# Edge filter of a graph network: biases as bf16 products, a ScalarE copy, and VectorE's key chain in single steps

### Which function is being tuned?

```python
h = jnp.maximum(_layernorm(x, axis=-1), 0.0)
# inside _L1_gnn_ref, with x = h:
h = x @ W_in2f.T + b_in2f
Wij = shifted_softplus(f_ij @ W_f1.T + b_f1)
Wij = Wij @ W_f2.T + b_f2
Wij = Wij * rcut_ij[:, None]
x_ij = h[idx_j] * Wij
agg = jax.ops.segment_sum(x_ij, idx_i, num_segments=n_atoms)
...
```

### Which lines change?

Both row biases of the edge filter (`b_in2f`, `b_f2`) go into TensorE's sums: each bias is split once into three bf16 parts, and a product of three rows of ones with these parts starts the sum in PSUM. ScalarE copies the `hf` rows out of PSUM; the messages read the second product straight from PSUM. VectorE's key chain and moments are cut into single stages, each with its own semaphore, and other stages stand between them in the list. GpSimd issues each gather one round later (lag -1 for -2).

```diff
+            link(v.memset(k.ones3[:, :], 1.0))
+            link(v.tensor_copy(part[:, 0, :, :], whole))
+            link(v.tensor_tensor(rest3[:, 0, :, :], whole, part[:, 0, :, :], ALU.subtract))
...
+            link(v.scalar_tensor_tensor(k.bias3[:, :, :], part[:, 2, :, :], k.ident[0:3, 2:3], rest3[:, 1, :, :], ALU.mult, ALU.add))
...
             def keys(i, s):
                 if known(i, 2):
-                    sp.wait_ge(s_keys, i - 1)
+                    sp.wait_ge(s_matched, i - 1)
...
-            for r in range(-2, pairs + 11):
-                for lag, stage in ((11, scatter), (-2, gather)):
+            for r in range(-1, pairs + 11):
+                for lag, stage in ((11, scatter), (-1, gather)):
...
-                v.tensor_tensor(hf[:, s, :, :], bank(k.ps_b, s, PAIR).rearrange("p (q n) -> p q n", q=2),
-                                k.B["L1_gnn_b_in2f"].unsqueeze(1).to_broadcast([P, 2, D]), ALU.add).then_inc(s_hf, 1)
...
+            def match(i, s):
...
+                    v.tensor_scalar(same[:, s % 2, q, :], krow[:, s % 2, 0:PAIR], k.add_col[:, bass.ds(i * 2 + q, 1)], None, ALU.is_equal).then_inc(s_same, 1)
+
+            def count(i, s):
+                dve.wait_ge(s_same, 2 * (i + 1))
...
+            def pick(i, s):
+                dve.wait_ge(s_dup, 2 * (i + 1))
+                v.tensor_scalar(is_first[:, :], dup[:, 1:2], 0.0, None, ALU.is_equal).then_inc(s_is_first, 1)
+
+            def match_next(i, s):
+                dve.wait_ge(s_is_first, i + 1)
+                v.scalar_tensor_tensor(cross[:, s, :], krow[:, s % 2, PAIR:PAIR + P], k.add_col[:, bass.ds(i * 2 + 1, 1)], is_first[:, :].to_broadcast([P, P]),
+                                       ALU.is_equal, ALU.mult, accum_out=later[:, :]).then_inc(s_matched, 1)
+
+            def add_later(i, s):
+                dve.wait_ge(s_matched, i + 1)
+                v.tensor_tensor(dup[:, 1:2], dup[:, 1:2], later[:, :], ALU.add).then_inc(s_later, 1)
+
+            def turn_aside(i, s):
+                dve.wait_ge(s_later, i + 1)
+                v.scalar_tensor_tensor(tgt[:, :], dup[:, :], 1.0, aside[:, bass.ds(i * 2, 2)], ALU.min, ALU.mult).then_inc(s_target, 1)
+
+            def place(i, s):
+                dve.wait_ge(s_target, i + 1)
                 if known(i, 4):
                     for q in range(2):
                         dve.wait_ge(s_add[q], 16 * (i - 3))
                 v.tensor_tensor(sidx[:, s, :], tgt[:, :], k.add_col[:, bass.ds(i * 2, 2)], ALU.add).then_inc(s_keys, 1)
-                klink.end()
 
             def messages(i, s):
                 dve.wait_ge(s_second, i + 1)
-                v.tensor_tensor(pair(fw, s), bank(k.ps_c, s, 0).rearrange("p (q n) -> p q n", q=2),
-                                k.B["L1_gnn_b_f2"].unsqueeze(1).to_broadcast([P, 2, D]), ALU.add).then_inc(s_fw, 1)
-                dve.wait_ge(s_fw, i + 1)
+                dve.wait_ge(s_hf, i + 1)
                 for q in range(2):
-                    made = v.scalar_tensor_tensor(msg[:, s % 2, q, 0:D], fw[:, s % 2, q, :], k.weight_col[:, bass.ds(i * 2 + q, 1)], hf[:, s, q, :], ALU.mult, ALU.mult)
+                    made = v.scalar_tensor_tensor(msg[:, s % 2, q, 0:D], bank(k.ps_c, s, q * P, P), k.weight_col[:, bass.ds(i * 2 + q, 1)], hf[:, s, q, :], ALU.mult, ALU.mult)
                 made.then_inc(s_msg, 1)
...
-            every_round(dve, ((7, keys), (7, messages), (5, soften), (4, hidden), (1, scale), (0, moments_of)))
+            every_round(dve, ((8, place), (7, match), (7, messages), (7, count), (5, soften), (7, pick), (4, hidden), (7, match_next),
+                              (1, scale), (0, measure), (7, add_later), (0, moments_of), (7, turn_aside)))
...
             def soften(i, s):
                 act.wait_ge(s_first, i + 1)
                 act.wait_ge(s_z, i + 1)
-                act.wait_ge(s_hf, i + 1)
+                if known(i, 4):
+                    act.wait_ge(s_msg, i - 3)
+                sc.activation(hf[:, s, :, :], bank(k.ps_b, s, PAIR).rearrange("p (q n) -> p q n", q=2), ACT.Copy).then_inc(s_hf, 1)
...
                 t.matmul(bank(k.ps_b, s, 0), k.f1_t[:, :], rbf_t[:, s % 2, :], start=True, stop=True)
+                t.matmul(bank(k.ps_b, s, PAIR), k.ones3[:, :], k.B3["L1_gnn_b_in2f"].unsqueeze(1).to_broadcast([3, 2, D]),
+                         start=True, stop=False, skip_group_check=True)
                 for q in range(2):
-                    last = t.matmul(bank(k.ps_b, s, PAIR + q * P, P), h_t[:, s % 2, q * P:(q + 1) * P], k.W["L1_gnn_W_in2f"], start=True, stop=True)
+                    last = t.matmul(bank(k.ps_b, s, PAIR + q * P, P), h_t[:, s % 2, q * P:(q + 1) * P], k.W["L1_gnn_W_in2f"],
+                                    start=False, stop=(q == 1), skip_group_check=True)
                 last.then_inc(s_first, 1)
 
             def second(i, s):
+                if known(i, 2):
+                    pe.wait_ge(s_msg, i - 1)
+                t.matmul(bank(k.ps_c, s, 0), k.ones3[:, :], k.B3["L1_gnn_b_f2"].unsqueeze(1).to_broadcast([3, 2, D]),
+                         start=True, stop=False, skip_group_check=True)
                 pe.wait_ge(s_ssp, i + 1)
-                if known(i, 2):
-                    pe.wait_ge(s_fw, i - 1)
...
             def sum_equal(i, s):
                 pe.wait_ge(s_msg, i + 1)
-                pe.wait_ge(s_keys, i + 1)
+                pe.wait_ge(s_same, 2 * (i + 1))
+                if known(i, 1):
+                    pe.wait_ge(s_matched, i)
...
```

More of the change, by code:

```diff
@@ L140, in load_constants @@
     k.o1_bias = k.sb("o1_bias", [P, 1])
+    k.ones3, k.bias3 = k.sb("ones3", [3, P], BF16), k.sb("bias3", [3, 4, D], BF16)
     k.conv_bias, parts = k.sb("conv_bias", [P, 1]), k.own("conv_bias_parts", [P, 2])
     k.raw = k.own("raw", [P, len(mats), P])
+    part, rest3 = k.own("part", [3, 3, 4, D], BF16), k.own("rest3", [3, 2, 4, D])
+    s_third = k.sem("s_third")
     s_const, s_load, s_pe, s_sum = k.sem("s_const"), k.sem("s_load"), k.sem("s_pe"), k.sem("s_sum")
     psw = k.ps_a
+    k.B3 = {m: k.bias3[:, n, :] for n, m in enumerate(rows[4:8])}
     k.W = {m: k.wt[:, n, :] for n, m in enumerate(mats)}
@@ L201, in _ @@
             dve.wait_ge(s_sum, n_mats + 4)
+            whole, v, link = k.bias[0:3, 4:8, :], nc.vector, Chain(dve, s_third, None)
+            dve.wait_ge(s_const, 6)
+            link(v.memset(k.ones3[:, :], 1.0))
+            link(v.tensor_copy(part[:, 0, :, :], whole))
+            link(v.tensor_tensor(rest3[:, 0, :, :], whole, part[:, 0, :, :], ALU.subtract))
+            link(v.tensor_copy(part[:, 1, :, :], rest3[:, 0, :, :]))
+            link(v.tensor_tensor(rest3[:, 1, :, :], rest3[:, 0, :, :], part[:, 1, :, :], ALU.subtract))
+            link(v.tensor_copy(part[:, 2, :, :], rest3[:, 1, :, :]))
+            link(v.tensor_scalar(rest3[:, 0, :, :], part[:, 0, :, :], k.ident[0:3, 0:1], None, ALU.mult))
+            link(v.scalar_tensor_tensor(rest3[:, 1, :, :], part[:, 1, :, :], k.ident[0:3, 1:2], rest3[:, 0, :, :], ALU.mult, ALU.add))
+            link(v.scalar_tensor_tensor(k.bias3[:, :, :], part[:, 2, :, :], k.ident[0:3, 2:3], rest3[:, 1, :, :], ALU.mult, ALU.add))
 def zero_rows(sp, k, table, sem):
@@ L527, in filter_edges @@
     rows, hf = sb("rows", [P, 4, 2, D]), sb("hf", [P, 4, 2, D])
-    h, z, soft, ssp, fw = (sb(x, [P, 2, 2, D]) for x in ("h", "z", "soft", "ssp", "fw"))
+    h, z, soft, ssp = (sb(x, [P, 2, 2, D]) for x in ("h", "z", "soft", "ssp"))
     same = sb("same", [P, 2, 2, PAIR])
@@ L541, in filter_edges @@
     (s_chain, s_var, s_rstd, s_scale, s_h, s_turned, s_turned_sb, s_first, s_z, s_hf, s_lnz, s_act,
-     s_ssp, s_second, s_fw, s_keys, s_msg, s_sums, s_link, s_preset, s_filled, s_soft, s_copied) = (
+     s_ssp, s_second, s_keys, s_msg, s_sums, s_same, s_dup, s_is_first, s_matched, s_later, s_target, s_preset, s_filled, s_soft, s_copied) = (
         k.sem(f"{name}_{x}") for x in (
             "chain", "var", "rstd", "scale", "h", "turned", "turned_sb", "first", "z", "hf", "lnz", "act",
-            "ssp", "second", "fw", "keys", "msg", "sums", "link", "preset", "filled", "soft", "copied"))
+            "ssp", "second", "keys", "msg", "sums", "same", "dup", "is_first", "matched", "later", "target", "preset", "filled", "soft", "copied"))
     def pair(tile, s):
@@ L631, in _, with measure @@
             v = nc.vector
-            link = Chain(dve, s_chain, 2)
-            klink = Chain(dve, s_link, 8)
-            def moments_of(i, s):
+            def measure(i, s):
                 o = s % 2
-                link.round(i)
                 dve.wait_ge(s_early[s], uses(i, s, 4, 1))
@@ L641, in moments_of @@
                     v.bn_stats(stats[:, o, q, :], rows[:, s, q, :]).then_inc(s_chain, 1)
-                link.k += 2
-                dve.wait_ge(s_chain, link.base + link.k)
+            def moments_of(i, s):
+                o = s % 2
+                dve.wait_ge(s_chain, 2 * (i + 1))
```

(30 more changed lines are left out.)

### What does the profiler show before the change?

One profiled execution on the slowest core, in us unless ns is written; L12 is line 12 of the kernel. 1 busy time (PEld: TensorE's weight loads), 2 busy tenths in 40 slices (PEclk: granted clock), 3 DMA queues, 4 the chain that ended last, 5 costly groups with the idle time before them and its releaser, 6 DMA issues. The chain is left out here.

```text
span 4757.2 us, 128126 instructions
## 1 busy us (share of the span) xinstructions
PE 4139.5 (87%) x29078; PEld 3560.9 (75%) x29079; DVE 3904.1 (82%) x13167; ACT 3063.2 (64%) x8460; POOL 3183.7 (67%) x3407
## 2 busy tenths in 40 slices
PE   2899999799999957777777776999979999969998
PEld 1899999799999946566666664666658888858887
DVE  4899999466566658888888886999969999958887
ACT  0899999544333435555555555999945555558886
POOL 1777776377777737777777774444478888667774
PEclk9899999899999978888788787999979999989999
DMA  1677777599898935555445556999958888879997
GB/s 56 188 246 243 247 243 245 162 270 265 258 266 256 272 95 83 82 82 82 81 82 83 82 81 147 297 298 297 292 117 196 197 195 197 190 179 252 252 252 197
DMA packets 1528948, 904.40 MB, mean 190 GB/s; under 512 B 142413, under 2 KB 1472368, under 8 KB 1528792
## 3 DMA queue, kind: packets, MB, share of 16 engines
q1 hardware_dynamic: 1409623, 745.99, 56.6%
q0 software_dynamic: 119168, 156.70, 19.0%
HBM read 550.85 MB, written 351.47 MB: 190 GB/s over the span
## 5 line engine op out<-in xcount | busy, mean ns | idle before, releaser
L1263 DVE TENSOR_TENSOR select<-lane,place 128x1024 f32<-128x1024 f32 x784 | 954.4, 1218 | 23.1 <-PEq L118 15.0
L619 POOL DMA_INDIRECT sums<-summed,sidx x392 | 628.7, 1604 | 132.1 <-issue 117.6
L1336 POOL DMA_INDIRECT stage<-x,src_col x392 | 445.1, 1135 | 279.8 <-issue 141.5
L1766 POOL DMA_INDIRECT stage<-table,src_col x392 | 495.9, 1265 | 99.0 <-issue 83.5
L1606 POOL DMA_INDIRECT stage<-table,src_col x392 | 398.6, 1017 | 152.8 <-issue 147.0
L1974 POOL DMA_INDIRECT stage<-table,src_col x392 | 399.9, 1020 | 130.7 <-issue 124.9
L1495 PE MATMUL ps_c<-ring,select 128*128 x3136 | 479.6, 276 | 0.0
L1704 PE MATMUL ps_c<-ring,select 128*128 x3136 | 478.2, 275 | 0.0
L1927 PEld LDWEIGHTS ps_c<-ring,select 128*128 128x128 f32 x3136 | 382.4, 192 | 95.2 <-issue 95.2
L2038 PEld LDWEIGHTS ps_c<-ring,select 128*128 128x128 f32 x3136 | 382.7, 192 | 94.3 <-issue 94.3
L912 POOL TENSOR_TENSOR x<-x,bias 128x512 f32<-128x512 f32 x196 | 254.4, 1298 | 295.8 <-POOLq L58 295.8
(11 more groups left out here) (241 smaller groups left out, 12097.0 us busy)
## 6 DMA issues: line engine op xcount, KB each, us to landing
table<-y SPq DMA_DIRECT2D x390, 264.0 KB, 4.8
node_x<-table SPq DMA_DIRECT2D x390, 264.0 KB, 3.8
table<-y SPq DMA_DIRECT2D x390, 256.0 KB, 3.2
sums<-zeros SPq DMA_DIRECT2D x195, 264.0 KB
agg<-sums SPq DMA_DIRECT2D x195, 264.0 KB, 5.1
node_x<-x SPq DMA_DIRECT2D x195, 256.0 KB, 3.0
node_x<-table SPq DMA_DIRECT2D x195, 256.0 KB, 3.9
res<-x SPq DMA_DIRECT2D x195, 256.0 KB
```

Of the source, the lines that this page charges most:

```text
L619: pool.indirect_dma_start(out=sums, out_offset=bass.IndirectOffsetOnAxis(ap=sidx[:, s, q:q + 1], axis=0), in_=summed[:, s, q, :], in_offse ...
L1263: return v.tensor_tensor(select[:, slot, :, :], k.lane[:, :].unsqueeze(1).to_broadcast([P, T * B, P]), k.place[:, bass.ds(i * T * B, T * B ...
L1336: pool.indirect_dma_start(out=stage[:, s, q, :], out_offset=None, in_=table, in_offset=bass.IndirectOffsetOnAxis(ap=k.src_col[:, e * B + q ...
L1766: pool.indirect_dma_start(out=stage[:, s, q, :], out_offset=None, in_=table, in_offset=bass.IndirectOffsetOnAxis(ap=k.src_col[:, e * B + q ...
```

### How long did it take before?

| | |
|---|---|
| time, median of 3 runs (lowest, highest) | 4747.14 us (4740.82, 4755.96) |
| profiled execution: time, span | 4759.02 us, 4757.2 us |
| whole span, busy: PE, DVE, ACT, POOL | 87%, 82%, 64%, 67% |
| stretch 2100 to 2400 us, inside the edge filter, busy: PE, DVE, ACT, POOL | 233.37, 262.48, 170.91, 214.53 us of 300 |
| granted TensorE clock in that stretch | 0.81 |

### Did it help?

Run time went down by 2.4%.

The kernel with the change takes 4634.15 us (median of 4 runs, 4627.38 to 4652.01), the kernel before 4749.86 us in the same comparison: ratio 0.9758, 95% interval 0.9741 to 0.9776, about 115 us less.

A forecast was written before the change was run, and what follows sets the result against it. The prediction took GpSimd's list, 5.1 us a round, as the next bound after VectorE and expected 5.3 us; 196 rounds times 0.55 us is 108 us less, about 4640 us, 8 times in 10 between 4605 and 4695.

The forecast's parts named there:

- VectorE first, GpSimd next: Edge filter: VectorE sets the 5.88 us round; once relieved to about 4.6 us, GpSimd limits, so 5.3 us is expected.
- sign that VectorE set the pace before: Edge filter before: ScalarE loses 233 of 600 us waiting for VectorE's shift, taken to show VectorE sets the pace.
- VectorE's savings: VectorE's list: bias additions of 0.42 and 0.41 us go, plus 0.4 to 0.6 us of the 1.39 us key chain.
- The gather a round later: GpSimd's list: issuing the gather later removes its wait for ScalarE, 1.03 us a round, so GpSimd's floor can be reached.
- The landing of the scatters: GpSimd: each scatter awaits the one a round before, 4.7 us median from issue; 5.1 us leaves little room for lateness.
- GpSimd's floor: Edge filter: two scatters of 1606 ns, a gather of 1024 ns and three 0.3 us gaps make 5.1 us a round.
- The strongest way to a slower kernel: TensorE's edge filter list: bias products cost some 0.47 us each, round about 6.2 us, about 4815 us; slower: 0.04.

### Why was the prediction right?

**The main cause.** The kernel is 2.4% faster because VectorE's list in the edge filter got shorter than GpSimd's, and the gain ends where GpSimd's list begins to set the pace. A round of two scatters and a gather on GpSimd takes 2 x 1651 + 1022 ns of work and three gaps of 0.30 us, 5.2 us in all, and these fill the stretch of the filter from 1900 to 2500 us without a rest (600.4 of 600 us). The first and the last scatter of the whole filter lay 1135.8 us apart before and lie 1012.0 us apart now, in the profile of the `sums` scatters (count, ns min/median/max, first to last start us), first of the kernel before, then after:

```profile
L619 POOL DMA_INDIRECT sums<-summed,sidx x392: 1548/1603/1816, 1765.3 to 2901.1; - x196
```

```profile
L635 POOL DMA_INDIRECT sums<-summed,sidx x392: 1547/1576/1848, 1754.6 to 2766.6; - x196
```

That is 123.8 us less between two profiled executions whose spans differ by 120.6 us (4757.2 and 4636.6), so the filter accounts for all of it. When the gather alone was taken off GpSimd, with other rows loaded by the sync engine in their place, the kernel took 0.9503 of the time before instead of 0.9758, and a round 4.6 us: GpSimd's list was the limit. What sets that round of 4.6 us is open.

**VectorE first, GpSimd next: right.** The prediction took 0.9 us for the two bias additions and 0.4 to 0.6 us for the key chain out of VectorE's list, and let only part of that become time, because GpSimd needs 5.1 us a round. It put the round at 5.3 us and took 0.55 us off it 196 times (from its own 5.88 us it would be 0.58); measured over the whole filter the round was 5.19 us (1012.0 / 195), down from 5.82 (1135.8 / 195), so 0.63 us. The floor sets the outcome, so the exact size of what VectorE saves hardly matters. That 4640 us lies as close as this to the measured 4634 us is in part luck: the prediction allowed 0.16 us a round for late landings, which the stretch does not show, and the two scatters of a round took 0.09 us longer than it assumed.

The prediction's sign that VectorE set the pace before, ScalarE's wait of 233 of 600 us for VectorE, can't tell this by itself: 162.3 us of that wait are left now that GpSimd sets the pace. What tells it is that VectorE, ahead of the last step of its key chain, waited only for itself before, 0.20 us a round, and now waits 1.08 us there for GpSimd's scatters.

**VectorE's savings: too small, without effect.** VectorE was put at 4.6 us a round, about 1.3 us less than before. Without the wait ahead of the last step of its key chain (`sidx`), VectorE needed about 5.7 us a round before (5.88 - 0.20) and needs about 4.1 us now (5.22 - 1.08), some 1.5 us less. The steps gave more than the 0.4 to 0.6 us estimated: with the chain in steps and the biases left on VectorE it was 4.9 us (5.22 - 0.30), nearly 0.8 us less. With the biases moved and the chain left whole it was just under 5.0 us (5.22 - 0.26), 0.7 us less, a little under the 0.83 us that the two additions had been put at.

Either half of the change alone brings VectorE's list just under GpSimd's: the biases moved alone gave a ratio of 0.9766, the steps alone 0.974, the whole 0.9758. In the halves VectorE has only 0.06 to 0.10 us a round of slack beyond its own 0.20 us, so the two lists are nearly equal there; the second half turns this into 0.88 us of slack, and no time comes of it. Whoever sees the second half bring nothing after the first would be wrong to call it useless for VectorE; it is that VectorE no longer sets the pace.

**The gather a round later: a wrong step that cost nothing.** The prediction took GpSimd's wait for ScalarE's `h`, 1.03 us a round (0.73 us without the gap that every transfer has), for something that the later gather had to remove. It was only the slack of an engine that was not the slowest. With the full change and the gather issued as early as before, the kernel took 0.975 of the time before, no different, and the wait for `h` was gone all the same.

**The landing of the scatters: no limit at this pace.** The prediction added some 0.16 us to GpSimd's floor for late landings, from a median of 4.7 us. In the stretch no scatter waited for a landing (in the whole filter 12 of 392 did, 9.0 us in all), and the listed median is 3.4 us now. What lies above the 5.1 us that were worked out is longer scatters, 1651 ns in the stretch for 1606 before. Landings do matter once the round is shorter: at 4.6 us, without the gather, GpSimd waited 147.7 of 600 us for them.

**The strongest way to a slower kernel: it did not come about.** It took the bias products at 0.47 us each on TensorE, like its f32 product of 256 columns, and TensorE's list for the longest. (In the kernel before, that f32 product is listed as two instructions a round of 465 ns each, so 0.47 us is half of it.) The bias products cost 283 and 269 ns, and TensorE went through a shorter round with more work. ScalarE's copy took 360 ns, and ScalarE still waits 162.3 of 600 us for VectorE.

**Why GpSimd has a floor.** The Trainium skill, "DMA: Bandwidth & Descriptors", section "SWDGE vs HWDGE vs iDMA", says that for transfers issued from GpSimd, indirect ones too, one of its cores computes the descriptors in software. The rows fit this, though they don't show what GpSimd does in that time: it is busy 1.02 us for each gather and about 1.6 us for each scatter, while a scatter's data lands 3.4 us from issue.

### What carries over to other kernels?

Before an engine is relieved, write down the list of each other engine per round, with the gaps between its instructions, for issuing indirect transfers too: the longest of the others is where the gain ends. An idle time that ends in a wait on the slowest engine's chain is slack and needs no repair. If two savings on one engine are each enough to reach another engine's floor, try each alone before making both.

### What was not expected of the hardware?

GpSimd has a gap of 0.30 us ahead of each indirect transfer even when nothing is awaited, 0.9 us of a 5.2 us round. The scatters of the kernel after come in two lengths, about 1.58 and 1.83 us, which is why their mean rose from 1606 to 1651 ns; with the biases moved alone the mean was 1572 ns, with the steps alone 1588 ns, but there the gathers took longer (1154 ns instead of 1022). All 70 long scatters of the stretch from 1900 to 2500 us have the whole of VectorE's step `z` (the first product's bias and maximum) inside them, beginning 1.1 us after the scatter; of the 159 others only 9 have. So the order of VectorE's stages may cost GpSimd time, though that was not tested and what makes the long ones was not isolated. A bf16 product of three rows with 256 columns took 269 to 283 ns as listed.
